# Output projections moved behind the last expert, gates read from PSUM, GpSimd's score products on batches 4 and 5

**Profile.** One profiled execution on the slowest core, in us unless ns is written; L12 is line 12 of the kernel. 1 busy time (PEld: TensorE's weight loads), 2 busy tenths in 40 slices (PEclk: granted clock), 3 DMA queues, 4 the chain that ended last, 5 costly groups with the idle time before them and its releaser, 6 DMA issues.

```text
span 380.1 us, 5577 instructions
## 1 busy us (share of the span) xinstructions
PE 292.1 (77%) x1910; PEld 248.7 (65%) x1910; DVE 349.2 (92%) x494; ACT 178.4 (47%) x396; POOL 253.0 (67%) x282
## 2 busy tenths in 40 slices
PE   0858348467954599698997999999999979988750
PEld 0746338466944588697987687866969766667320
DVE  5968999999998899999999999999999969996596
ACT  3558375644462051512123557576664376952040
POOL 2099986685200777777774497788777637768991
PEclk9957859785995699899999999999999998999655
DMA  7499999000000111111111964233342231139745
GB/s 189 101 208 226 257 310 276 16 0 0 3 0 0 47 54 56 51 58 49 58 50 41 298 177 121 76 100 102 96 119 71 64 103 50 41 110 367 214 129 166
DMA packets 62107, 42.33 MB, mean 111 GB/s; under 512 B 5689, under 2 KB 58750, under 8 KB 62078
## 3 DMA queue, kind: packets, MB, share of 16 engines
q1 hardware_dynamic: 57470, 32.45, 32.8%
q0 software_dynamic: 4608, 9.51, 7.4%
HBM read 18.65 MB, written 23.30 MB: 110 GB/s over the span
## 4 chain that ended last, share of the span: by engine, by line
PE 44%; DVE 22%; ACT 10%; POOL 9%; issue 7%; SPq 4%; DMA 3%; DVEq 0%; ACTq 0%; POOLq 0%
PE banks L1063 12%; PE banks L1030 8%; PE banks L1021 8%; POOL prod L1445 6%; PE banks L1044 5%; PE banks L917 4%; DVE score L518 3%; ACT flat L1342 3%; POOL last_rows L1515 2%; DVE prod L342 2%; DVE qkv_h L767 2%; SPq L359 2%; DVE prod L331 2%; PE banks L896 2%; PE banks L1089 1%
## 5 line engine op out<-in xcount | busy, mean ns | idle before, releaser
L1479 POOL DMA_INDIRECT slot_rows<-rows_all,scatter_at x64 | 61.5, 961 | 45.2 <-DVE scatter_at L655 26.0
L1515 POOL DMA_INDIRECT expert_rows<-flat,to_at x70 | 69.0, 986 | 27.9 <-issue 17.8
L342 DVE TENSOR_TENSOR prod<-score,banks 128x2048 f32<-128x2048 f32 x28 | 61.9, 2265 | 0.0
L1063 PE MATMUL banks<-c_identf,prod 128*128 128x128 f32 x448 | 51.8, 278 | 2.2 <-DVE prod L342 2.2
L1445 POOL TENSOR_TENSOR prod<-rows_all,block_kv 128x64 f32<-128x64 f32 (+3 forms) x64 | 48.3, 793 | 7.7 <-DVE score L518 7.7
L1063 PEld LDWEIGHTS banks<-c_identf,prod 128*128 128x128 f32 x448 | 50.8, 145 | 2.5 <-DVE prod L342 2.5
L1021 PE MATMUL banks<-flat 128*128 128x512 f32 (+1 forms) x96 | 39.0, 550 | 7.4 <-ACT flat L1342 5.2
L1030 PE MATMUL banks<-flat 128*128 128x128 f32 x320 | 37.0, 275 | 0.0
L1030 PEld LDWEIGHTS banks<-flat 128*128 128x128 f32 x320 | 36.8, 192 | 0.3
L1021 PEld LDWEIGHTS banks<-flat 128*128 128x128 f32 x96 | 17.9, 196 | 27.2 <-issue 17.4
L917 PE MATMUL banks<-wx,qkv_h 128*128 128x128 f32 x192 | 26.3, 292 | 5.5 <-DVE xn_all L559 3.9
(11 more groups left out here) (226 smaller groups left out, 633.4 us busy)
## 6 DMA issues: line engine op xcount, KB each, us to landing
slot_rows<-prod SPq DMA_DIRECT2D x20, 264.0 KB, 7.6
flat<-slot_rows SPq DMA_DIRECT2D x16, 264.0 KB, 3.5
expert_rows<-prod SPq DMA_DIRECT2D x8, 512.0 KB, 6.0
xn_all<-in_x SPq DMA_DIRECT2D x4, 512.0 KB, 4.9
last_rows<-prod SPq DMA_DIRECT2D x4, 512.0 KB, 8.0
flat<-in_w SPq DMA_DIRECT2D x16, 128.0 KB, 2.3
qkv_h<-expert_rows SPq DMA_DIRECT2D x4, 512.0 KB, 6.6
prod<-expert_rows SPq DMA_DIRECT2D x4, 512.0 KB, 9.4
```

The lines of the kernel that those rows point to most:

```text
L342: return eng.tensor_tensor(value_pair(a // 2)[:, a % 2, :].rearrange("p (g h d) -> p g h d", g=H, h=H), p.rearrange("p h g -> p g h").unsq ...
L1063: i = M.matmul(head_bank(s, p)[:, a * P:(a + 1) * P], value_pair(p)[:, a % 2, g * D:(g + 1) * D], C["identf"][:], is_transpose=True, start ...
L1479: Q.indirect_dma_start(slots_d, bass.IndirectOffsetOnAxis(ap=scatter_at[:, k, n:n + 1], axis=0), z2x[:, h, s, part], None, element_offset= ...
L1515: Q.indirect_dma_start(expert_d if e < E - 1 else last_d, bass.IndirectOffsetOnAxis(ap=to_at[:, e % 3, a:a + 1], axis=0), ye[:, e % 2, a, ...
```

**Starting point.**

- median of three runs: 381.26 us
- profiled execution: 381.95 us
- its span in the trace: 380.1 us
- mean granted TensorE clock: 0.877
- TensorE matmul busy: 292.1 us (77%)
- VectorE busy: 349.2 us (92%)
- ScalarE busy: 178.4 us (47%)
- GpSimd busy: 253.0 us (67%)
- share of the chain that ended last: PE 44%, DVE 22%, ACT 10%, POOL 9%, issue 7%

**Task.**

```python
xn = layernorm(x)
# attention branch: for every token, scores between its 16 heads
q, k, v = rope(xn @ Wq + bq), rope(k_of(kv)), v_of(kv)      # kv = (xn @ Wdown + bdown) @ Wup + bup
att = softmax(einsum("bthd,btgd->bthg", q, k) / sqrt(8))
s = einsum("bthg,btgd->bthd", att, v).reshape(B, T, D) @ Wout + bout
# gate branch: attention over the batch axis, then top-2 of 8 experts, 1280 slots each
h1 = xn + attention(layernorm(xn)) @ proj
moe = sum over the two chosen experts of p * (gelu(z2 @ w1[e]) @ w2[e])
out = x + s * silu(h1 + moe)
```

**Modification.** The output projections of batches 2 to 5 move behind expert 7, each into a PSUM bank of its own (`ATTENTION_BANK`), and so do those of 6 and 7; VectorE multiplies SiLU into them in PSUM and adds x from there. ScalarE's copies of them for batches 2 to 5 go. GpSimd makes half of the score products of batches 4 and 5, the first ahead of expert 0 and the second during it. In the tail TensorE adds the rows of batches 2 and 3, GpSimd those of 0 and 1 (and gates them), VectorE those of 4 to 7 and the gates of the other six. The orders of reads, SiLUs and stores follow, and batch 7 is no longer done in two halves.

```diff
-POOL_SCORES = {5: 0, 6: 2}
+POOL_SCORES = {4: None, 5: 0}
-COPY_AFTER = {0: 6}
+COPY_AFTER = {}
-OUT_AFTER = {0: 2, 2: 3, 4: 4, 6: 5}
-PE_ROWS, POOL_ROWS, DVE_ROWS = (2,), (5, 6, 3), (4, 0, 1, 7)
-BASE_ORDER = (4, 5, 0, 6, 1, 3, 7, 2)
-READ_ORDER = (4, 5, 0, 1, 6, 2, 3, 7)
-SILU_ORDER = (4, 5, 0, 1, 6, 2, 3, 7)
-POOL_GATES, DVE_GATES = (5, 3), (4, 0, 1, 2)
+PE_ROWS, POOL_ROWS, DVE_ROWS = {2: 0, 3: 6}, (0, 1), (4, 5, 6, 7)
+BASE_ORDER = (4, 5, 6, 7, 0, 1, 2, 3)
+READ_ORDER = (4, 0, 5, 1, 6, 2, 7, 3)
+SILU_ORDER = (4, 5, 0, 6, 1, 7, 2, 3)
+POOL_GATES, DVE_GATES = (0, 1), (4, 5, 2, 3, 6, 7)
+STORE_ORDER = (4, 5, 0, 2, 3, 1, 6, 7)
+ATTENTION_BANK = {2: 1, 3: 2, 4: 3, 5: 4, 6: 7, 7: 5}
...
+            def gated(s):                                   # VectorE
+                attention, nth = bank[ATTENTION_BANK[s]], DVE_GATES.index(s) + 1
+                dve.wait_ge(W["attn_ready"], s + 1)
                 dve.wait_ge(W["silu_done"], silus(s))
-                V.tensor_tensor(v_all[:, s, at], v_all[:, s, at], attention, ALU.mult)
+                V.tensor_tensor(attention, attention, v_all[:, s], ALU.mult)
...
-                V.tensor_tensor(xr[:, s, tiles], xr[:, s, tiles], v_all[:, s, at]..., ALU.add)
+                V.tensor_tensor(xr[:, s], attention..., xr[:, s], ALU.add)
...
-            for s in DVE_ROWS[:2]:
+            for n, s in enumerate(DVE_ROWS):
                 row_last(s)
-            gated(DVE_GATES[0])
-            for s in DVE_ROWS[2:]:
-                row_last(s)
-            for s in DVE_GATES[1:]:
+                if n:
+                    gated(DVE_GATES[n - 1])
+            for s in DVE_GATES[len(DVE_ROWS) - 1:]:
                 gated(s)
-            gated_late()
-            for p in range(2):
-                gated_last(p)
...
             for e in range(E):                              # TensorE
                 expert(e)
-                if e in OUT_AFTER:
-                    attention_out(OUT_AFTER[e])
...
             pe.wait_ge(W["part_kept"], PARTS * E)
+            attention_out(2)
+            attention_out(3)
             q_read(S - 2)
-            for s in PE_ROWS:
-                tail_start(s)
+            attention_out(4)
+            tail_start(2)
             turn_rows(S - 2)
             turn_sums(S - 1)
+            attention_out(5)
             for p in range(2):
                 sum_values(S - 1, p)
-            for s in PE_ROWS:
-                tail_base(s)
+            tail_base(2)
             attention_out(S - 2)
-            for p in range(2):
-                last_bias(p)
-                attention_out_last(p)
+            pe.wait_ge(W["ao_done"], S + 1)
+            tail_start(3)
+            tail_base(3)
+            attention_out(S - 1)
             for s in PE_ROWS:
                 tail_sum(s)
...
                 keep_outer(s + 1, 1)                        # ScalarE, batches 0 to 2
+                if s + 3 in POOL_SCORES:
+                    copy_q(s + 3)
...
-                if e in OUT_AFTER:
-                    keep_attention(OUT_AFTER[e])
...
+            for s in [i for i, after in POOL_SCORES.items() if after is None]:
+                score_products(s)                           # GpSimd, ahead of expert 0
             pool.wait_ge(W["zero_rows"], 16 * ZEROS)
             read_slots(0)
```

More of the change, by code:

```diff
@@ L76 @@
 Q_AFTER = {0: 6, 2: 7}
-PE_ROWS, POOL_ROWS, DVE_ROWS = (2,), (5, 6, 3), (4, 0, 1, 7)
-BASE_ORDER = (4, 5, 0, 6, 1, 3, 7, 2)
-READ_ORDER = (4, 5, 0, 1, 6, 2, 3, 7)
-SILU_ORDER = (4, 5, 0, 1, 6, 2, 3, 7)
-POOL_GATES, DVE_GATES = (5, 3), (4, 0, 1, 2)
+PE_ROWS, POOL_ROWS, DVE_ROWS = {2: 0, 3: 6}, (0, 1), (4, 5, 6, 7)
[5 more added lines that the diff above has]
+ATTENTION_BANK = {2: 1, 3: 2, 4: 3, 5: 4, 6: 7, 7: 5}
 ZEROS = S + S // TOPK
-LAST_OUT = (4, 5)
-OUT_USES = ("k0", "k1", "k2", "k3", "t0", "o0", "k4", "t1", "o1", "k5", "k6", "k7", "t2", "o2", "t3", "o3", "t4", "t5", "o4", "o5", "r6", "t7", "o6")
+OUT_USES = ("k0", "k1", "k2", "k3", "t0", "o0", "k4", "t1", "o1", "k5", "k6", "k7", "t2", "t3", "t4", "t5", "r6", "t7", "o6")
 def build(nc, x, wq, bq, wdown, bdown, wupk, wupv, wout, bout, ln1w, ln1b, ln2w, ln2b,
@@ L411, in store @@
                 sp.dma_start(out[s].rearrange("(a p) d -> p a d", p=P), xr[:, s]).then_inc(y_out[s % 2], 16)
-            for s in SILU_ORDER:
+            for s in STORE_ORDER:
                 if s in POOL_GATES:
                     sp.wait_ge(W["pool_res"], POOL_GATES.index(s) + 1)
-                    store(s)
-                elif s in DVE_GATES:
+                else:
                     sp.wait_ge(W["res_done"], DVE_GATES.index(s) + 1)
-                    store(s)
-            sp.wait_ge(W["res_done"], len(DVE_GATES) + 1)
-            store(S - 2)
-            for p in range(2):
[L423 to L426, removed]
+                store(s)
+            for par in range(2):
+                sp.wait_ge(y_out[par], 16 * (S // 2))
         @block.vector
@@ L761, in row_last @@
                 V.tensor_tensor(yb[:, s], yb[:, s], rows_before(s)[:, :, 0, :], ALU.add).then_inc(W["row_done"], 1)
-            def residual_of(s, at, attention, nth):
-                tiles = slice(at.start // D, at.stop // D)
+            def gated(s):
+                attention, nth = bank[ATTENTION_BANK[s]], DVE_GATES.index(s) + 1
+                dve.wait_ge(W["attn_ready"], s + 1)
                 dve.wait_ge(W["silu_done"], silus(s))
-                V.tensor_tensor(v_all[:, s, at], v_all[:, s, at], attention, ALU.mult).then_inc(W["gate_done"], 1)
+                V.tensor_tensor(attention, attention, v_all[:, s], ALU.mult).then_inc(W["gate_done"], 1)
                 dve.wait_ge(W["gate_done"], nth)
                 dve.wait_ge(W["tail_in"], 16)
[L770 to L782, removed]
+                V.tensor_tensor(xr[:, s], attention.rearrange("p (a d) -> p a d", d=D), xr[:, s], ALU.add).then_inc(W["res_done"], 1)
             dve.wait_ge(W["zero_out"], 16 * 2 * CT)
@@ L1084, in attention_out @@
             def attention_out(s):
-                pe.wait_ge(W["rows_kept"] if s == OWN_VALUES else W["ao_done"], 1 if s == OWN_VALUES else s + 1)
-                out_bank_free(f"o{s}")
-                M.matmul(bank[OUT_BANK].rearrange("p (a d) -> p a d", a=TT), C["ones1"][:], C["bout"][:].unsqueeze(1).broadcast_to([1, TT, D]), start=True, stop=False)
+                pe.wait_ge(W["rows_kept"] if s == OWN_VALUES else W["ao_done"], 1 if s == OWN_VALUES else s + 1 + (s == S - 1))
+                dst = bank[ATTENTION_BANK.get(s, OUT_BANK)]
+                if dst is bank[OUT_BANK]:
+                    out_bank_free(f"o{s}")
+                M.matmul(dst.rearrange("p (a d) -> p a d", a=TT), C["ones1"][:], C["bout"][:].unsqueeze(1).broadcast_to([1, TT, D]), start=True, stop=False)
                 for a in range(TT):
-                    i = M.matmul(bank[OUT_BANK][:, a * D:(a + 1) * D], k_all[:, s, a * P:(a + 1) * P], C["wout"][:], start=False, stop=(a == TT - 1))
+                    i = M.matmul(dst[:, a * D:(a + 1) * D], k_all[:, s, a * P:(a + 1) * P], C["wout"][:], start=False, stop=(a == TT - 1))
                 i.then_inc(W["attn_ready"], 1)
             def tail_start(s):
-                M.matmul(bank[PE_ROWS.index(s)].rearrange("p (a d) -> p a d", a=TT), C["identf"][:], xn_all[:, :, s, :], start=True, stop=False)
+                M.matmul(bank[PE_ROWS[s]].rearrange("p (a d) -> p a d", a=TT), C["identf"][:], xn_all[:, :, s, :], start=True, stop=False)
             def tail_base(s):
@@ L1099, in tail_base @@
                 for k in range(TOPK):
-                    M.matmul(bank[PE_ROWS.index(s)].rearrange("p (a d) -> p a d", a=TT), C["identf"][:], rows_before(s)[:, :, k, :], start=False, stop=False)
+                    M.matmul(bank[PE_ROWS[s]].rearrange("p (a d) -> p a d", a=TT), C["identf"][:], rows_before(s)[:, :, k, :], start=False, stop=False)
             def tail_sum(s):
                 pe.wait_ge(last_in[s], 16)
[L1105 to L1115, removed]
+                M.matmul(bank[PE_ROWS[s]].rearrange("p (a d) -> p a d", a=TT), C["identf"][:], yb[:, s], start=False, stop=True).then_inc(W["tail_sum"], 1)
             project_v(1)
@@ L1384, in gates @@
                 if s in PE_ROWS:
-                    act.wait_ge(W["tail_sum"], PE_ROWS.index(s) + 1)
-                    A.activation(v_all[:, s, :], bank[PE_ROWS.index(s)], ACT.Silu).then_inc(W["silu_done"], 1)
+                    act.wait_ge(W["tail_sum"], list(PE_ROWS).index(s) + 1)
+                    A.activation(v_all[:, s, :], bank[PE_ROWS[s]], ACT.Silu).then_inc(W["silu_done"], 1)
                 else:
@@ L1411, in _ @@
             exponentials(PE_SCORES - 1)
-            copy_q(PE_SCORES + 1)
             for e in range(E):
```

**Forecast.** The prediction took TensorE to bound the experts almost without a gap and VectorE to set the end in the tail. Its sum was 381.3 - 6.4 (experts) - 5.0 (tail) = 369.9, predicted as 370 us, 363 to 377 in 8 of 10 cases.

**Effect.** The kernel now needs 1.4% less time.

| | before | changed |
|---|---|---|
| median, 20 runs each | 382.38 us | 380.07 us |
| lowest to highest | 380.75 to 383.48 us | 373.54 to 382.86 us |
| profiled execution, its span | 381.95, 380.1 us | 381.03, 379.1 us |
| mean granted TensorE clock in it | 0.877 | 0.878 |

The ratio is 0.9858, 95% interval 0.9825 to 0.9891: faster by 1.4%. The changed kernel's runs spread over 9 us, and the ratio leaves out the 13 of 20 that lie more than 1.5% above the fastest, so it is kinder than the medians of all runs, whose ratio is 380.07 / 382.38 = 0.994.

A forecast was written before the change was run, and what follows sets the result against it.

The forecast's parts named there:

- GpSimd's product of batch 4 would hold VectorE 1.5 us: Before batch 5's sums: VectorE, ready near 211.9, waits 1.5 us for GpSimd until about 213.4; batch 5's value products end at 288.1.
- The last expert comes 6.4 us earlier: In the experts: four output projections of 2.14 us leave TensorE, 8.6 us, of which 6.4 us arrive at the last expert.
- The fourth projection: Among the experts: counted like each output projection at 1.05 + 1.09 = 2.14 us of TensorE's chain, next expert right behind it.
- In the tail VectorE sets the end, and gates from PSUM save it 5.0 us: In the tail: gate products and additions with attention in PSUM lose a 1.0 us penalty, five on the chain, 5 us.
- Behind the last expert TensorE otherwise waits for VectorE's last value products: Behind the last expert: the four moved projections, 8.6 us, go where TensorE would otherwise wait for VectorE.
- The strongest way to the other side: Behind the last expert: projections at half clock, some 4.2 us each, push batch 7's sums and all gates 10 us or more; 385 us.

**Why the prediction missed: the tail, and a projection that was hidden already.**

The prediction was 370 us: 381.3 less 6.4 us in the experts and 5.0 us in the tail, with a range of 363 to 377. Measured were 380.07 us against 382.38, a ratio of 0.9858 (0.9825 to 0.9891). **The main cause: the projections that left the experts came back as TensorE's work behind the last expert, where VectorE waits for TensorE, and much of it ran at half clock.** In the profile they stood ahead of batch 7's value sums. The sums ended at 360.55 us instead of 349.80, VectorE stood still for 13.2 us, and the tail from the last expert's first scatter took 45.0 us instead of 41.9. With the four projections left out, and nothing else changed, the kernel took 374.24 us where the changed one took 379.24 on the same chip. With one of the four moved between the halves of the sums and two behind them, VectorE waited 4.18 us for the sums and 5.38 us at the end, and the ratio to the kernel before was 0.9877 (0.9844 to 0.9909) where the changed kernel had 0.9907 (0.9877 to 0.9938). So what is shown to cost is the presence of the four projections in the tail; that their place ahead of the sums costs is not shown.

*GpSimd's product of batch 4 would hold VectorE 1.5 us, and the value products of batch 5 end at 288.1.* Right: 1.80 us and 287.70. With the score products put back where they were, the time was 378.83 us, not to be told from the changed kernel's 379.24 on the same chip.

*The last expert comes 6.4 us earlier.* It came 4.1 us earlier in one profile (334.12 against 338.25) and 5.2 us in a second one of the same kernel (333.06). Up to batch 5's sums the count was nearly right (4.8 us, where 292.5 - 288.1 = 4.4 was expected). The fourth projection, behind expert 6, was counted as a whole 2.14 us, and there TensorE had been filling a wait: ScalarE stood between expert 6 and expert 7 with a table load and an exponential, and expert 7's first evictions wait for those. ScalarE in the kernel before, with the copy of the projection (L1380) that goes:

```profile
325.39 1.28 ACT L1335 ACT_TABLE_LOAD   x1
326.69 1.06 ACT L1335 ACTIVATE score<-score 128x1024 f32<-128x1024 f32 x1
327.65 0.57 ACT L1380 COPY qkv_h<-banks 128x512 f32<-128x512 f32 x1
328.14 1.90 ACT L1342 ACTIVATE flat<-banks,c_ln2b,c_ln2w 128x512 f32<-128x512 f32 x3
...
329.07 2.39 PE L1021 MATMUL banks<-flat 128*128 128x512 f32 x6 [0.36 <-ACT flat L1342]
```

In the changed kernel TensorE waits there. The table load starts 4.48 us earlier than before and TensorE's first matmul of expert 7 5.00 us earlier, so the removal of the fourth projection and its copy gave 0.5 us and not 2.14. The matmuls of expert 7 then run in part at half clock, which leaves 4.1; in the second profile they ran at full clock, which left the 5.2:

```profile
320.91 1.28 ACT L1306 ACT_TABLE_LOAD   x1
322.20 1.06 ACT L1306 ACTIVATE score<-score 128x1024 f32<-128x1024 f32 x1
...
324.07 6.23 PE L999 MATMUL banks<-flat 128*128 128x512 f32 x12 [2.00 <-ACT flat L1313]
```

The table load's 1.28 us is what the Trainium skill, page ScalarE activation tables: per-element evaluation and per-set limits, section What a function is on this engine, gives (1283 ns); the traces agree.

*In the tail VectorE sets the end, and gates from PSUM save it 5.0 us.* This is the step that failed, the term of the sum with the largest miss. The gates beside GpSimd's work did get faster as said, 0.69 us instead of 1.75; but most of the changed kernel's gates ran after GpSimd had ended its work, where operands in SBUF had cost the kernel before 0.69 us too. The Trainium skill, SBUF — State Buffer, section Who interferes with whom, says that a VectorE instruction with at most one SBUF input, outside the two-port modes, does not contend with GpSimd; the 0.69 us beside GpSimd's running addition agrees. But the sum treated VectorE as if it would have work all along, and put its wait for TensorE at nothing. VectorE does its work in program order, and the last rows of all batches stand behind the normalising of batch 7, which needs TensorE's sums. Instead of -5.0 us the tail gave +3.1. Even without the projections it took 372.6 - 333.33 = 39.3 us, 2.6 less than before, not 5.0 less: there VectorE waited 4.33 and 1.66 us for the last expert's rows, and TensorE's row sums for batches 2 and 3, and four gates in line behind them, set the end.

*Behind the last expert TensorE otherwise waits for VectorE's last value products.* In the kernel before it did not wait for them: it started batch 7's sums at 342.65, while VectorE made the last products until 344.39, and ahead of them it waited only 0.85 and 0.87 us, both for ScalarE. The projections took 2.14, 3.85, 3.87 and 2.16 us, with the start of a row sum and the turns ahead of the fourth. The time that TensorE had free lay behind those sums, 3.87 us of waiting for data.

*The strongest way to the other side: four projections at half clock, 4.2 us each, push batch 7's sums by 10 us or more, 385 us.* The mechanism is what happened, and the delay came out as said (10.75 us), though by other parts: two projections at 3.9 us, two at 2.1, and the sums themselves, 8.71 us instead of 7.15. The 385 us was too high: the experts' 4.1 us stayed, and not all of the delay reached the end, since without it VectorE waits for the rows.

The half clock is the second half of the cause. From TensorE's first work behind the last expert to the end of batch 7's sums the kernel before takes 10.06 us and the changed one 24.93. Of these 14.9 us more, the four projections at full clock are 8.6 and, by estimate, the half clock is 6.3. In the changed kernel's runs the time goes with the mean granted clock: 373.54 us at 0.910, 374.69 at 0.899, 381.03 at 0.878 (with exceptions, 382.86 at 0.892). The fastest of them is as fast as the kernel without the four projections (373.82 to 374.95), so at a good clock they may cost little; no profile was kept of that run. With 16 useless transposes each in experts 6 and 7, where TensorE had waited for ScalarE, the kernel took 375.83 us instead of 379.24, and the clock was back at 0.98 in 350 to 356 us where the changed kernel on the same chip had 0.50. Left open: how much of the 5 us is the full-clock work and how much the clock, how the useless transposes act, and why the clock falls just behind the last expert.

The parts of the change, by ratios to the kernel before: new rows, orders and score products with the projections still among the experts 0.9970; with the projections moved 0.9907 (0.9858 in the longer set of runs); with the projections left out 0.9786. Moving them is a gain, of less than a third of the 8.6 us that they took: 0.6% or 2.4 us by 0.9970 and 0.9907, which come from two chips.

**What to carry to other kernels.**

Work taken off a stage that an engine limits has to go where that engine is idle *ahead of nothing that others wait for*: read the receiving stage's queue in program order, and ask which other engine stands behind its next result. Price moved matmuls at the clock of the stage they go to, and count the removal of filler work as nothing where the engine would then wait for another one. Where the moved work must share a queue with a result that others wait for, putting the result first moves the wait to the end of the queue; here that alone gave no gain clear of noise.

**What the runs showed of the hardware that was not expected.**

The granted clock fell to 0.50 (1.2 GHz of 2.4) while TensorE was busy: 6.00 of 6.00 us in 338 to 344 us, after a busy row of expert matmuls with waits of 0.85 us at most since 324 us (a wait of 2.00 us ended there). In all five profiles of kernels with whole projections there (the changed kernel twice, with useless transposes, with the score products put back, with the sums moved forward) it fell during the first or the second of them; in the three kernels without (the kernel before, projections left out, projections put back among the experts) it was 1.00 in 338 to 344 us, though TensorE had less to do (4.27 of 6.00 us in the kernel before). And during batch 7's sums, which are transposes, it came back: with the sums moved forward, 32 of them took 5.29 us and the next 32 took 3.66 us, and the clock was 0.60 in 338 to 344 and 1.00 in 344 to 350 us. The Trainium skill, TensorE: Matmul & The Clock Gate, section What's actually happening, has the clock go down after idle time and up after busy time; the rise agrees, the fall in a stretch that the profile calls busy does not. No run here parts the kinds of matmul.
